# A three-stage transformer kernel: setup work of GpSimd moved to a later stage, and two more chunks of W2 split in two parts

## The chip, the cores and the metric

One core of one Trainium2 chip runs the whole kernel. The metric is the device time of one execution in microseconds (us); before the change its median over three runs is 899.06 us. TensorE is called PE here, VectorE DVE, ScalarE ACT, GpSimd POOL and SyncE SP, as in the profile.

## What is computed

The input x has 32 sequences of 256 rows with 128 channels. Three blocks follow each other:

```python
x = x + 0.5 * ffn(layernorm(x))
x = x + attention(layernorm(x))
x = x + 0.5 * ffn(layernorm(x))
```

`ffn` normalises its input once more, takes softmax probabilities over 8 experts from it, and mixes the experts' outputs. Expert 0 has the clean weights W1, b1, W2, b2, the other seven share one perturbed copy, so only two experts are computed:

```python
k = max(1, int(n * 0.05)); s = sort(abs(w).ravel()); bot, top = s[k-1], s[n-k]
tier = where(abs(w) >= top, -1, where(abs(w) <= bot, 1, 0))
w_perturbed = w + 0.8 * w * tier
y_e = gelu(x @ W1_e + b1_e) @ W2_e + b2_e          # e = clean, perturbed
out = p[0] * y_clean + (1 - p[0]) * y_perturbed
```

`attention` is causal linear attention with 16 heads of 8 channels: q and k are projected to 64 relu features a head (`proj`), the products of query and key features are masked with a lower triangle, multiplied with the values, and divided by their row sums plus 1e-6.

## The kernel before, in words

**Tiles.** The 8192 rows are 16 tiles (NT) of 512 rows. All of x stays in SBUF. Each engine has its own hand-written program; they are tied together by semaphores alone, so the order of the instructions on each engine is exactly the order in the code, and an engine that waits holds up all that stands behind it.

**Stages.** (1) The clean tiles: for each tile the clean expert of the first ffn (`clean_body` on each engine), interleaved with a bisection for the two thresholds of W1 and W2, bit by bit, two bits a tile. DVE compares (L915) and updates the found bits (L973), PE counts, ACT copies the counts. (2) The perturbed tiles (`perturbed_body`): the perturbed expert for the 16 tiles. A DVE cast and subtraction (`split_again`, L992 and L994) split the tile's normalised rows in a rounded part and a rest, and PE's first hidden product of the tile waits for them (`xnT_split_again`). (3) Attention (`attn_body`). (4) The last ffn (`ffn_body`), with both experts, 4 chunks of the hidden width each, thus K2 = 8 chunks k a tile, k = 0 to 3 clean, 4 to 7 perturbed.

**Split products.** Where a matrix product is split, each operand is a rounded part (type fp32r) and a rest, and three products are summed: high by high, high by low, low by high (`mm3`). In the last stage the hidden activations of chunks 1, 2, 3, 5, 6 and 7 are split: ACT rounds them (L484, `HIGH_ACT`), and the rest is a subtraction on POOL for chunks 1 and 7 (L739) and on DVE for chunks 2, 3, 5 and 6 (L1138). PE then runs L1541, L1542 and L1543 for the chunk. Chunks 0 and 4 are not split: there PE runs one float32 product (L1545), which stands in the trace as two instructions.

**DVE in a tile of the last stage:** statistics of the next tile's rows (L927, L933), four small operations on the router's logits (L1152 to L1155, behind PE's transposition L1566), the rest of chunk 2, `normalise` (L982), `add_expert` (L1004), the rests of chunks 3 and 5, the split of the next tile's rows (L992, L994), the rest of chunk 6, `probabilities`, `add_expert`.

**POOL in a tile of the last stage:** `rstd_pow` behind DVE's statistics, the rest of chunk 1 (L739), the powers of two of the logits (L749, `pow`), `second_norm`, the rest of chunk 7.

**POOL in the clean tiles.** In each tile `rstd_pow` and `second_norm` (L720 to L730), which DVE waits for. Behind single tiles stand setup steps for later stages: the two value buffers `v_aug` are zeroed (L822 and L824, behind tiles 3 and 4), the attention constants are made (`attention_constants`, behind tile 5), `bv_wide` is filled (L830, tile 6), the feature weights are rounded (L834, tile 7) and their rest is formed (L837, tile 8), and the rest of the query and key weights is formed (L841, tile 9). DVE turns a row of the attention constants into a column (`delta_col`, L1302 and L1304) between its clean tiles 12 and 13.

**Order at the border of stages 1 and 2 on POOL:** b1 perturbed, then the two operations on all logits (L865, L867), then b2 perturbed, ending with the memset L870. After it POOL has only three small norms and a shift until the attention. The parts of the feature weights are placed by two DMAs of SP that wait for L837; nothing that SP has to do in stages 1 and 2 stands behind them.

The functions that the change touches follow.

## Time and profile before

| | us |
|---|---|
| median of 3 runs | 899.06 |
| lowest, highest | 898.92, 899.57 |
| the profiled execution, its own time | 898.77 |
| its span in the trace | 896.5 |
| PE busy | 871.8 (97%) |
| DVE busy | 681.5 (76%) |
| ACT busy | 571.9 (64%) |
| POOL busy | 359.9 (40%) |

The span is the time from the first to the last instruction of the trace; 2.27 us of the profiled execution lie around it. Busy time is the sum over an engine's instructions. The weight loads of PE (PEld) overlap its products. The granted clock of PE is 1.00, its upper level (2.4 GHz), in all of the stages. The stages lie at about 10 to 162 us (clean), 162 to 276 us (perturbed), 276 to 667 us (attention) and 667 to 896.5 us (last ffn).

### The profile page before, as it was taken

What the parts mean: (1) busy time and instruction counts of PE and PEld (TensorE: products, weight loads), DVE (VectorE), ACT (ScalarE), POOL (GpSimd) and SP (SyncE); (2) the same over time, 40 slices, a digit from 0 to 9 for tenths busy, and PEclk for the clock granted to TensorE, in tenths of its full rate; (3) what the DMA queues carried; (4) which work ended last, traced back from release to release, by engine and by line L of the source; (5) the groups of instructions that cost most, each with busy time, mean ns of one, the idle gap of its engine ahead of it and who ended that gap; (6) DMA issues with size and microseconds to landing.
All of it is one profiled execution on the core that took longest, in us unless ns stands there. A gap on an engine that the chain in (4) does not pass through costs nothing.

```text
span 896.5 us, 24979 instructions
## 1 busy us (share of the span) xinstructions
PE 871.8 (97%) x8466; PEld 625.0 (70%) x8466; DVE 681.5 (76%) x1923; ACT 571.9 (64%) x1075; POOL 359.9 (40%) x475
## 2 busy tenths in 40 slices
PE   5999999999999999999999999999999999999997
PEld 3655565566666777777877777777876677777775
DVE  6888988855476778888777778788769777777775
ACT  3655566655456666666665666666556777787785
POOL 5455554200001124221221122222118888888884
PEclk9999999999999999999999999999999999999999
DMA  9100000000004444444433334444410000000000
GB/s 230 25 1 2 12 2 1 1 0 0 0 0 97 118 119 103 112 117 117 108 98 97 98 98 110 117 99 113 119 38 21 14 23 14 21 23 12 23 23 24
DMA packets 46799, 52.70 MB, mean 59 GB/s; under 512 B 8032, under 2 KB 25952, under 8 KB 46752
## 3 DMA queue, kind: packets, MB, share of 16 engines
q1 hardware_dynamic: 45456, 52.06, 22.4%
q8 instruction: 30, 0.49, 0.2%
q10 hardware_dynamic: 1296, 0.01, 0.1%
q14 instruction: 17, 0.14, 0.1%
HBM read 5.58 MB, written 4.19 MB: 11 GB/s over the span
## 4 chain that ended last, share of the span: by engine, by line
PE 88%; DVE 5%; ACT 4%; issue 1%; POOL 1%; DMA 0%; POOLq 0%; DVEq 0%; SPq 0%; ACTq 0%
PE bank L1629 14%; PE bank L1662 7%; PE bank L1640 6%; PE bank L1477 6%; PE bank L1382 6%; PE bank L1429 5%; PE bank L1384 5%; PE bank L1383 5%; PE bank L1610 5%; PE bank L1665 3%; PE bank L1545 3%; PE bank L1377 3%; PE bank L1541 2%; PE bank L1543 2%; PE bank L1542 2%; PE bank L1602 2%
## 5 line engine op out<-in xcount | busy, mean ns | idle before, releaser
L1192 DVE TENSOR_TENSOR aw<-bank,causal 128x512 f32<-128x512 f32 x256 | 159.0, 682 | 46.7 <-PE bank L1629 45.7
L1629 PEld LDWEIGHTS bank<-qf,kf 64*128 64x128 f32 x2048 | 122.6, 187 | 19.3 <-issue 6.7
L1629 PE MATMUL bank<-qf,kf 64*128 64x128 f32 x2048 | 134.7, 278 | 1.2 <-DVE kf L1242 1.0
L594 ACT COPY aw<-bank 128x512 f32<-128x512 f32 x128 | 68.7, 589 | 76.2 <-PE bank L1640 76.2
L577 ACT ACTIVATE qf<-bank 128x512 f32<-128x512 f32 x128 | 69.3, 594 | 50.7 <-PE bank L1610 50.7
L749 POOL TENSOR_TENSOR ez<-two,z 128x32 f32<-128x32 f32 x16 | 93.9, 5866 | 8.0 <-DVE z L1155 8.0
L768 POOL TENSOR_TENSOR anTl<-xnT,anTh 128x512 fp32r<-128x512 f32 x14 | 17.9, 1281 | 197.0 <-ACT anTh L616 197.0
L720 POOL TENSOR_TENSOR var_eps<-mean_var,eps_tile 128x4 f32<-128x4 f32 x48 | 10.0, 208 | 194.7 <-DVE mean_var L933 194.7
L1662 PE MATMUL bank<-aw,v_aug 128*32 128x256 f32 x1024 | 80.2, 385 | 0.0
L1429 PE MATMUL bank<-qf,w_clean 128*128 128x512 f32 x128 | 68.8, 622 | 0.0
L1640 PE MATMUL bank<-qf,kf 64*128 64x128 f32 x1024 | 68.1, 272 | 0.0
L469 ACT ACTIVATE qf<-bank,b_clean 128x512 f32<-128x512 f32 x64 | 44.1, 689 | 31.4 <-PE bank L1384 31.4
L1138 DVE TENSOR_TENSOR qk_stack<-qf,qk_stack 128x512 fp32r<-128x512 f32 x64 | 44.8, 699 | 24.0 <-ACT qk_stack L484 23.5
L1640 PEld LDWEIGHTS bank<-qf,kf 64*128 64x128 f32 x1024 | 62.7, 188 | 0.0
L1477 PE MATMUL bank<-qf,w_perturbed 128*128 128x512 f32 x128 | 60.5, 592 | 0.4 <-ACT qf L505 0.4
L484 ACT CAST qk_stack<-qf 128x512 fp32r<-128x512 f32 x96 | 59.4, 618 | 1.6
L1209 DVE RECIPROCAL rden<-den 128x128 f32<-128x128 f32 x64 | 57.6, 923 | 0.6 <-DMA ctxv<-ctxT 0.6
L1242 DVE TENSOR_SCALAR kf<-bank 128x512 f32<-128x512 f32 x64 | 43.4, 678 | 19.1 <-PE bank L1610 17.0
L505 ACT ACTIVATE qf<-bank,b_perturbed 128x512 f32<-128x512 f32 x64 | 43.7, 688 | 20.8 <-PE bank L1384 19.8
L505 ACT ACTIVATE qf<-bank,b_clean 128x512 f32<-128x512 f32 x64 | 44.0, 687 | 18.4 <-PE bank L1425 16.8
L469 ACT ACTIVATE qf<-bank,b_perturbed 128x512 f32<-128x512 f32 x64 | 44.0, 688 | 18.1 <-PE bank L1384 18.1
L782 POOL TENSOR_TENSOR ctxnT<-ctxv,rden 128x512 f32<-128x512 f32 x15 | 19.3, 1284 | 87.2 <-DVE rden L1209 87.2
(245 smaller groups left out, 2167.1 us busy)
## 6 DMA issues: line engine op xcount, KB each, us to landing
qk_stack<-qk_high SPq DMA_DIRECT2D x128, 128.0 KB, 2.7
qk_stack<-qk_low SPq DMA_DIRECT2D x128, 128.0 KB, 2.7
den<-ctxT SPq DMA_DIRECT2D x32, 128.0 KB, 2.0
ctxv<-ctxT SPq DMA_DIRECT2D x32, 128.0 KB, 2.0
out_x<-x_all SPq DMA_DIRECT2D x16, 256.0 KB, 2.3
x_all<-in_L_attn_x SPq DMA_DIRECT2D x7, 512.0 KB, 6.9
x_all<-in_L_attn_x SPq DMA_DIRECT2D x2, 256.0 KB, 5.2
w_clean<-in_L_ffn_W SPq DMA_DIRECT2D x2, 256.0 KB, 5.4
```

What stands on the lines that cost most here:

```text
L469: nc.scalar.activation(hid[k % 4][:, :], H_BANK[k % 3][:, :], ACT.Gelu_apprx_tanh, bias=b1c[e][:, c:c + 1]).then_inc(hid_ready, 1)
L484: nc.scalar.copy(hidh[k % 4], hid[k % 4][:, :]).then_inc(high_act, 1)
L505: nc.scalar.activation(hid[k][:, :], (PH_BANK[k] if e else H_BANK[k % 2])[:, :], ACT.Gelu_apprx_tanh, bias=b1c[e][:, k:k + 1]).then_inc(hi ...
L577: nc.scalar.activation(dst[2 * (g % 2) + y][:, :], src[y][:, :], ACT.Relu).then_inc(feat_ready, 1)
L594: nc.scalar.copy(aw[g % 2][:, :, e, :, P:S], CROSS_BANK[e][:, :].rearrange("p (b y t) -> p b y t", b=NSEQ, y=2)).then_inc(cross_ready, 1)
L749: nc.gpsimd.tensor_tensor(ez[:, :, :], two[:, :, :], z[:, :, :], ALU.pow).then_inc(ez_ready, 1)
L1192: V.tensor_tensor(blocks, DIAG_BANK[b][e][:, :].rearrange("p (y k t) -> p y k t", y=2, k=2), causal[:, :].unsqueeze(1).unsqueeze(1).to_bro ...
L1429: mm(Y_BANK[0][:, :], w2[0][:, k, :], hid[k][:, :], start=(k == 0), stop=(k == FC - 1)).then_inc(hid_used, 1)
L1477: mm(PY_BANK[:, :], w2[1][:, k, :], hid[k][:, :], start=start, stop=stop).then_inc(hid_used, 1)
L1629: last = mm(DIAG_BANK[b][e][:, at:at + P], k[rows, cols], q[rows, cols], start=True, stop=True)
L1640: last = mm(CROSS_BANK[e][:, at:at + P], k[rows, b * S:b * S + P], q[rows, b * S + P:(b + 1) * S], start=True, stop=True)
L1662: mm(C_BANK[rows, b * S:(b + 1) * S], keys, scored[:, 0:S], start=(y == 0 and b == 0), stop=False, tile_position=(0, j * VW), skip_group_c ...
```

## The change

Three things are done. On POOL the setup steps leave the clean tiles and stand in one block behind the memset L870 (in the perturbed tiles), in this order: rounding of the feature weights, their rest, the rest of the query and key weights, the two memsets of `v_aug`, the attention constants, `bv_wide`. POOL's loop over the clean tiles then begins at 3 instead of 10. On DVE the wait for `bv_wide` and the two `delta_col` operations move from the clean tiles to the place ahead of the perturbed tile NT-2. In the last stage chunks 0 and 4 are split as the others are, except in the first tile: ACT rounds them, DVE forms their rest, PE runs three products instead of the float32 one. The rest of chunk 0 stands on DVE between the statistics and the logits, that of chunk 4 behind that of chunk 3.

```diff
-        HIGH_ACT, HIGH_DVE, LOW_POOL, LOW_DVE = (1, 2, 3, 5, 6, 7), (), (1, 7), (2, 3, 5, 6)
+        WHOLE, LOW_POOL, LOW_DVE = (0, 4), (1, 7), (0, 2, 3, 4, 5, 6)
+
+        def split_count(u, k, some, first):
+
+            skipped = sum(1 for w in WHOLE if w in some and (w < k or not first))
+            return len(some) * u + some.index(k) + 1 - skipped
...
@@ ACT, ffn_body
-                    if k in HIGH_ACT:
+                    if not (first and k in WHOLE):
                         act.wait_ge(hid_ready, K2 * t + k + 1)
                         nc.scalar.copy(hidh[k % 4], hid[k % 4][:, :]).then_inc(high_act, 1)
...
@@ POOL
             clean_body(2)
             matrix_scaled(1, w2)
-            clean_body(3)
-            nc.gpsimd.memset(v_aug[0][:, :, :], 0.0).then_inc(late_step, 1)
-            clean_body(4)
-            nc.gpsimd.memset(v_aug[1][:, :, :], 0.0).then_inc(late_step, 1)
-            clean_body(5)
-            attention_constants()
-            clean_body(6)
-            pool.wait_ge(late_loaded, 16 * N_LATE)
-            for r in range(SUB):
-                nc.gpsimd.tensor_copy(bv_wide[:, r, :].rearrange("p (y o c) -> p y o c", y=2, o=SETS),
-                                      bv_rows[:, :].rearrange("p (o y c) -> p y o c", y=2, o=SETS)).then_inc(bv_ready, 1)
-            clean_body(7)
-            pool.wait_ge(proj_loaded, 16 * N_PROJ)
-            nc.gpsimd.tensor_copy(proj_parts[:, :], proj_copies[:, :].bitcast(F32)).then_inc(proj_rounded, 1)
-            clean_body(8)
-            pool.wait_ge(proj_rounded, 1)
-            nc.gpsimd.tensor_tensor(proj_copies[:, :], proj_copies[:, :].bitcast(F32), proj_parts[:, :].bitcast(F32),
-                                    ALU.subtract).then_inc(feat_w_ready, 1)
-            clean_body(9)
-            pool.wait_ge(setup_copied, 4)
-            nc.gpsimd.tensor_tensor(wqk_l[:, :, :], wqk_t[:, :, :], wqk_h[:, :, :].bitcast(F32),
-                                    ALU.subtract).then_inc(feat_w_ready, 1)
-            with pool.Fori(10, NT - 1) as i:
+            with pool.Fori(3, NT - 1) as i:
                 clean_body(i)
...
             nc.gpsimd.memset(zeros[:, :], 0.0).then_inc(b_ready, 1)
 
+            pool.wait_ge(proj_loaded, 16 * N_PROJ)
+            nc.gpsimd.tensor_copy(proj_parts[:, :], proj_copies[:, :].bitcast(F32)).then_inc(proj_rounded, 1)
+            pool.wait_ge(proj_rounded, 1)
+            nc.gpsimd.tensor_tensor(proj_copies[:, :], proj_copies[:, :].bitcast(F32), proj_parts[:, :].bitcast(F32),
+                                    ALU.subtract).then_inc(feat_w_ready, 1)
+            pool.wait_ge(setup_copied, 4)
+            nc.gpsimd.tensor_tensor(wqk_l[:, :, :], wqk_t[:, :, :], wqk_h[:, :, :].bitcast(F32),
+                                    ALU.subtract).then_inc(feat_w_ready, 1)
+            for v in v_aug:
+                nc.gpsimd.memset(v[:, :, :], 0.0).then_inc(late_step, 1)
+            attention_constants()
+            pool.wait_ge(late_loaded, 16 * N_LATE)
+            for r in range(SUB):
+                nc.gpsimd.tensor_copy(bv_wide[:, r, :].rearrange("p (y o c) -> p y o c", y=2, o=SETS),
+                                      bv_rows[:, :].rearrange("p (o y c) -> p y o c", y=2, o=SETS)).then_inc(bv_ready, 1)
             rstd_pow(NT)
...
@@ DVE, ffn_body
                 if not last:
                     stats(n + 1, following)
+                if not first:
+                    hid_low(u, 0, first)
 
                 dve.wait_ge(z_psum, t + 1)
...
-                hid_low(u, 3)
-                if 4 in HIGH_DVE:
-                    hid_high(u, 4)
-                    hid_low(u, 4)
+                hid_low(u, 3, first)
+                if not first:
+                    hid_low(u, 4, first)
...
@@ DVE, main
-            dve.wait_ge(late_ready, 1)
-            V.tensor_tensor(delta_rows[:, :], delta_rows[:, :], ident[:, :], ALU.mult).then_inc(delta_step, 1)
-            dve.wait_ge(delta_step, 1)
-            V.tensor_reduce(delta_col[:, :], delta_rows[:, :], AX_X, ALU.add).then_inc(delta_ready, 1)
             with dve.Fori(5 + 2 * FC, NT - 1) as i:
                 clean_body(i)
...
             perturbed_body(NT - 3, to_last=2)
+            dve.wait_ge(bv_ready, SUB)
+            dve.wait_ge(late_ready, 1)
+            V.tensor_tensor(delta_rows[:, :], delta_rows[:, :], ident[:, :], ALU.mult).then_inc(delta_step, 1)
+            dve.wait_ge(delta_step, 1)
+            V.tensor_reduce(delta_col[:, :], delta_rows[:, :], AX_X, ALU.add).then_inc(delta_ready, 1)
             perturbed_body(NT - 2, to_last=1)
...
@@ PE, ffn_output
-                if k in LOW_POOL or k in LOW_DVE:
+                if not (first and k in WHOLE):
                     if k in LOW_POOL:
                         pe.wait_ge(low_pool, len(LOW_POOL) * u + LOW_POOL.index(k) + 1)
                     else:
-                        pe.wait_ge(low_dve, len(LOW_DVE) * u + LOW_DVE.index(k) + 1)
+                        pe.wait_ge(low_dve, split_count(u, k, LOW_DVE, first))
                     mm(Y_BANK[e][:, :], w2h[e][:, c, :], hidh[k % 4], start=start, stop=False)
                     mm(Y_BANK[e][:, :], w2h[e][:, c, :], hidl[k % 4], start=False, stop=False)
                     last = mm(Y_BANK[e][:, :], w2l[e][:, c, :], hidh[k % 4], start=False, stop=stop)
```

## Rows read from the trace of the kernel before

**Rows 1.** Busy time of each engine in two stretches (clean tiles; last stage)

```profile
core 0: us, PE busy (x) PEld busy (x) DVE busy (x) ACT busy (x) POOL busy (x), PEclk, DMA share, GB/s
10.00:160.00 150.00, 146.47 (x1191) 88.39 (x1192) 127.17 (x554) 91.35 (x220) 73.29 (x175) 1.00 0.12 29
690.00:745.00 55.00, 54.66 (x271) 39.69 (x270) 43.07 (x146) 42.66 (x73) 47.59 (x38) 1.00 0.07 20
```

**Rows 2.** Timeline of ACT, clean tiles: start us, us, instruction, idle time before it

```profile
42.02 0.69 ACT L541 ACTIVATE kf<-bank,b_clean 128x512 f32<-128x512 f32 x1 [0.81 <-PE bank L1429]
72.29 0.69 ACT L541 ACTIVATE kf<-bank,b_clean 128x512 f32<-128x512 f32 x1 [0.81 <-PE bank L1429]
100.25 0.69 ACT L541 ACTIVATE kf<-bank,b_clean 128x512 f32<-128x512 f32 x1 [0.81 <-PE bank L1429]
110.66 0.69 ACT L541 ACTIVATE kf<-bank,b_clean 128x512 f32<-128x512 f32 x1 [0.81 <-PE bank L1429]
138.48 0.69 ACT L541 ACTIVATE kf<-bank,b_clean 128x512 f32<-128x512 f32 x1 [0.81 <-PE bank L1429]
148.09 0.69 ACT L541 ACTIVATE kf<-bank,b_clean 128x512 f32<-128x512 f32 x1 [0.81 <-PE bank L1429]
```

**Rows 3.** Timeline of POOL and DVE, clean tiles: setup steps and DVE's update beside them

```profile
47.17 1.91 POOL L822 MEMSET v_aug<- 128x2176 f32 x1
...
88.03 1.71 POOL L834 CAST proj_parts<-proj_copies 128x1024 fp32r<-128x1024 f32 x1
88.75 1.00 DVE L973 TENSOR_TENSOR found<-found,keep 128x2 int32<-128x2 int32 x1
...
97.36 3.02 POOL L837 TENSOR_TENSOR proj_copies<-proj_copies,proj_parts 128x1024 fp32r<-128x1024 f32 x1
98.08 2.31 DVE L973 TENSOR_TENSOR found<-found,keep 128x2 int32<-128x2 int32 x1
```

**Rows 4.** Timeline of DVE and POOL at the border of the clean and perturbed tiles

```profile
162.15 0.90 DVE L992 CAST xnTh<-xnT_all 128x512 fp32r<-128x512 f32 x1 [0.33 <-PE bank L1425]
162.84 1.33 POOL L867 TENSOR_TENSOR z_all<-z_all,logit_b 128x512 f32<-128x512 f32 x1
163.08 1.64 DVE L994 TENSOR_TENSOR xnTl<-xnT_all,xnTh 128x512 fp32r<-128x512 f32 x1
```

**Rows 5.** Timeline of POOL, DVE and PE, first perturbed tiles

```profile
168.04 0.10 POOL L870 MEMSET zeros<- 128x4 f32 x1
168.12 0.69 DVE L1061 TENSOR_TENSOR z_all<-z_all,zmax_all 128x512 f32<-128x512 f32 x1
169.18 0.69 DVE L994 TENSOR_TENSOR xnTl<-xnT_all,xnTh 128x512 fp32r<-128x512 f32 x1
171.79 0.39 PE L1383 MATMUL bank<-xnTl,w1h_perturbed 128*128 128x512 f32 x1
...
179.11 0.39 PE L1383 MATMUL bank<-xnTl,w1h_perturbed 128*128 128x512 f32 x1
...
185.77 0.39 PE L1383 MATMUL bank<-xnTl,w1h_perturbed 128*128 128x512 f32 x1
```

**Rows 6.** Chain that ended last, a tile of the last stage: start us, us, what

```profile
743.60 0.86 PE bank L1545 x2
744.45 0.23 PE bank L1382
```

**Rows 7.** Waits, 683 to 890 us (15 tiles): us in total, times, longest us

```profile
ACT qf L469 <- PE bank L1384: 45.6, 60, 2.1
DVE qk_stack L1138 <- ACT qk_stack L484: 23.5, 32, 1.2
DVE z L1152 <- PE bank L1566: 18.0, 14, 2.5
```

**Rows 8.** Timeline of POOL, ACT and DVE, a tile of the last stage

```profile
744.22 5.93 POOL L749 TENSOR_TENSOR ez<-two,z 128x32 f32<-128x32 f32 x1 [0.58 <-DVE z L1155]
744.75 0.62 ACT L484 CAST qk_stack<-qf 128x512 fp32r<-128x512 f32 x1
746.84 0.68 DVE L1138 TENSOR_TENSOR qk_stack<-qf,qk_stack 128x512 fp32r<-128x512 f32 x1
```

More of the change, by code:

```diff
@@ L730, in second_norm, with hid_low, ffn_body @@
                 nc.gpsimd.tensor_tensor(dst, ratio[:, :], minus_half[:, :], ALU.pow).then_inc(rstd2_ready, 1)
-            def hid_low(u, k):
+            def hid_low(u, k, first):
                 q = K2 * (u + NT) + k
                 pool.wait_ge(hid_ready, q + 1)
-                if k in HIGH_ACT:
-                    pool.wait_ge(high_act, len(HIGH_ACT) * u + HIGH_ACT.index(k) + 1)
-                else:
-                    pool.wait_ge(high_dve, len(HIGH_DVE) * u + HIGH_DVE.index(k) + 1)
+                pool.wait_ge(high_act, split_count(u, k, range(K2), first))
                 nc.gpsimd.tensor_tensor(hidl[k % 4], hid[k % 4][:, :], hidh[k % 4].bitcast(F32),
                                         ALU.subtract).then_inc(low_pool, 1)
-            def ffn_body(u, last=False):
+            def ffn_body(u, first=False, last=False):
                 t, n = u + NT, u + 2 * NT
@@ L746, in ffn_body @@
                 for k in LOW_POOL[:-1]:
-                    hid_low(u, k)
+                    hid_low(u, k, first)
                 pool.wait_ge(z_ready, u + 1)
@@ L751, in ffn_body @@
                     second_norm(t + 1, n + 1, rstd2[:, :])
-                hid_low(u, LOW_POOL[-1])
+                hid_low(u, LOW_POOL[-1], first)
             def split_w2(e):
@@ L887, in _ @@
             second_norm(NT, 2 * NT, rstd2[:, :])
-            with pool.Fori(0, NT - 1) as i:
+            ffn_body(0, first=True)
+            with pool.Fori(1, NT - 1) as i:
                 ffn_body(i)
@@ L1126, in perturbed_body, with hid_low @@
                     stats(NT + 2, 2)
-            def hid_high(u, k):
+            def hid_low(u, k, first):
                 dve.wait_ge(hid_ready, K2 * (u + NT) + k + 1)
-                V.tensor_copy(hidh[k % 4], hid[k % 4][:, :]).then_inc(high_dve, 1)
-            def hid_low(u, k):
-                dve.wait_ge(hid_ready, K2 * (u + NT) + k + 1)
-                if k in HIGH_ACT:
-                    dve.wait_ge(high_act, len(HIGH_ACT) * u + HIGH_ACT.index(k) + 1)
-                else:
-                    dve.wait_ge(high_dve, len(HIGH_DVE) * u + HIGH_DVE.index(k) + 1)
+                dve.wait_ge(high_act, split_count(u, k, range(K2), first))
                 V.tensor_tensor(hidl[k % 4], hid[k % 4][:, :], hidh[k % 4].bitcast(F32),
@@ L1156, in ffn_body @@
                                 ALU.subtract).then_inc(z_ready, 1)
-                if 2 in LOW_DVE:
-                    hid_low(u, 2)
+                hid_low(u, 2, first)
                 if not last:
@@ L1170, in ffn_body @@
                     ctx_multiplied(NT - 1, SUB * NT)
-                hid_low(u, 5)
+                hid_low(u, 5, first)
                 if not last:
@@ L1176, in ffn_body @@
                         split_xnT(n + 1, anTh, anTl)
-                if 6 in LOW_DVE:
-                    hid_low(u, 6)
+                hid_low(u, 6, first)
                 probabilities(t, ez[:, :, :])
@@ L1530, in ffn_hidden, with ffn_output @@
                 mm3(H_BANK[k % 3][:, :], w1h[e][:, c, :], w1l[e][:, c, :], high, low).then_inc(hid_psum, 1)
-            def ffn_output(u, k):
+            def ffn_output(u, k, first=False):
                 e, c = divmod(k, FC)
@@ L1584, in ffn_body @@
                         y_transposed(t, 0)
-                    ffn_output(u, k - 3)
+                    ffn_output(u, k - 3, first)
                 if last:
```

3 lines of the change are left out of this document (removed).

## The prediction, made before the change was run

> **What bounds the kernel now.** I first read the busy time by stage. In the clean tiles and in the last stage PE is busy 98 and 99% of the time at a granted clock of 1.00, DVE 85 and 78%, POOL 49 and 87% [rows 1]. So PE sets the pace in both, and what helps is fewer PE microseconds, or fewer moments in which another engine makes PE late. The second view is a mark that comes once in each clean tile, ACT's copy L541 [rows 2]: its distances show which tiles are longer than the others. The third is what POOL and DVE do side by side in those tiles [rows 3]. For the last stage I read the chain that ended last and the waits [rows 6, 7].
>
> The profiled execution took 898.77 us, 0.29 under the median of 899.06; the sum is made against its trace and then laid on the median.
>
> **Clean tiles: what goes.** The three tiles from 72.29 to 100.25 hold only `bv_wide`, the rounding L834 and the start of L837, and take 27.96 us, 9.32 each; the three from 110.66 to 138.48 take 9.27 each [rows 2]. The three from 42.02 to 72.29 hold the two `v_aug` memsets and the attention constants and take 30.27, so 30.27 - 3 x 9.32 = 2.31 too much. The tile from 100.25 to 110.66 takes 10.41, 1.09 too much: in it DVE's update L973, two numbers wide, lasted 2.31 us and ended at 100.39, when POOL's L837 ended (97.36 + 3.02 = 100.38) [rows 3]. DVE stands still while that POOL instruction reads and writes. The tile from 138.48 to 148.09 takes 9.61, 0.34 over 9.27; DVE's two `delta_col` operations lie there. Removed: 2.31 + 1.09 + 0.34 = **3.74 us**. Bounds: nothing, if PE's own work already fills these tiles, and 3.9, if the base is 9.27 throughout. I take 3.74, as the base tiles have the same DVE and PE work. The clean tiles' norms on POOL stay, and lose only what stood in front of them.
>
> **Perturbed tiles: what comes.** POOL is free from 168.14, behind L870 [rows 5], and now starts its block there. Nothing on POOL that others need soon stands behind it; `rstd_pow(NT)` waits for statistics that come in the third perturbed tile. SP's two DMAs of the placed feature weights wait for L837 some 70 us longer and are needed only at the attention. What counts is DVE. From 168.12 it runs L1061, the cast L992 and the subtraction L994 (the split for perturbed tile 1) without a gap, to 169.87 [rows 5]. How POOL gets in between is seen just before, at 162 us: L992 ran 0.90 us, POOL's next two-input operation L867 was there before it ended, and the L994 behind it took 1.64 instead of 0.69, 0.95 more [rows 4]. So the engine that waits gets its turn when the other's instruction ends. Then: L1061 ends 168.8; POOL's rounding goes first, 1.0 us by the wait of L973 for it [rows 3], to 169.8; L992 to 170.2; POOL's subtraction, 2.3 us by the 2.31 of L973 [rows 3], to 172.5; L994 to 173.1. PE's first product that reads this split is at 171.79, and one product of 0.23 [rows 6] stands ahead of it and waits with it, so PE needs the split at 171.56, 1.69 after it is ready today. PE stops for 173.2 - 171.6 = 1.6 us. Part is given back: from 171.79 to 179.11 this tile takes 7.32 us, the next 6.66 (185.77 - 179.11) [rows 5]; the 0.66 is PE's wait for ACT, which loads the tables for the exponential and back, and runs out while PE stands still. Net **+1.0 us**. Bounds: 0, if both DVE operations get ahead of POOL; and +3.1, if the steps take all of the 1.71 and 3.02 that their rows show [rows 3] and both go ahead of the cast (+2.4 net), and one 1.91 us memset [rows 3] catches the next tile's cast (+0.7, if I allow that split a room of 1.2, less than the 1.69 of this one). I take the value of the order that rows 4 show. The memsets, the constants and `bv_wide`, some 7 us of POOL by the memsets' 1.91 each and small ones behind, fall on the next tile and a half; DVE has long idle stretches there, and I cost them at nothing more. If that cover is missing, the 0.7 above is the price.
>
> The `delta_col` operations come back ahead of perturbed tile NT-2, about 0.6 us of DVE, where DVE waits for ACT's copy of the first projection anyway; I cost them at nothing, at most 0.34 as in the clean tile.
>
> **Last stage.** A chunk that isn't split costs PE 0.86 us, a product of rounded parts 0.23 [rows 6]. So three of them cost 0.69 and a chunk gets 0.17 shorter: 2 chunks x 15 tiles x 0.17 = **5.1 us** less.
>
> What must fit beside it, per tile: two ACT casts of 0.62 and two DVE subtractions of 0.68 [rows 8]. ACT waits for PE's hidden products 60 times in 15 tiles, 0.76 us on average [rows 7]; two of these waits, behind the first chunk of each expert, take one cast each. DVE waits for PE's transposed logits ahead of L1152 in 14 of the 15 tiles, 1.29 us on average, and ahead of L1138 32 times, 0.73 us [rows 7]: the rest of chunk 0 goes into the former, that of chunk 4 into the latter, ahead of chunk 5. DVE's load per tile of 207 / 15 = 13.8 us goes from 78% of that, 10.8, to 12.2. POOL loses at most one 0.68 to the rest of chunk 0, which then stands beside `rstd_pow`; in exchange POOL's rest of chunk 1 comes later and no longer falls on DVE's logits. Who is late next: DVE's `normalise` ahead of PE's transposition, the thinnest room that I see. In the one tile without the wait for the logits (14 of 15), the second, the rest of chunk 0 has no cover: between 0 and its 0.68 I take **+0.4**.
>
> POOL's power L749 runs 5.93 us from 744.22, and DVE's L1138 at 746.84 took its usual 0.68 within it [rows 8]; so that power does not hold DVE up, and the new subtraction of chunk 4, which falls there too, should cost 0.68. The Trainium skill (SBUF — State Buffer, Terms) speaks against the change at this point: the SBUF ports that DVE and GpSimd share are locked for an instruction's whole length, and the other engine blocks. With L837 and L973 the trace agrees (2.31 us), with L749 it doesn't.
>
> **Sum.** -3.74 + 1.0 - 5.1 + 0.4 = -7.44. On the profiled execution 891.3, on the median 899.06 - 7.44 = **891.6 us**.
>
> **The rivals.**
> - The block is free: DVE's two operations get ahead. For it: DVE is at work when POOL arrives. Against: rows 4. 890.6, chance 0.12.
> - The block costs its upper bound, +3.1. For it: the recorded 3.02 of L837. 893.7, chance 0.08.
> - DVE has no room in the last stage, and a tile stays as long as it is: each gain at PE turns into a wait for a rest. For it: idle time is spread over four places, and a delay anywhere reaches `normalise`. Against: the room in rows 7. 899.06 - 3.74 + 1.0 = 896.3, chance 0.12.
> - The change doesn't do what it says in the clean tiles, since PE at 98% fills them whatever POOL does. Against: the tiles of 10.41 and 9.32 differ by POOL's work. 899.06 + 1.0 - 5.1 + 0.4 = 895.4, chance 0.04.
> - Slower: DVE's rest of chunk 4 waits for POOL's power. It would be ready at 746.84 + 0.68 = 747.52 and start at 744.22 + 5.93 = 750.15, 2.63 later. DVE's tile is then 12.2 + 2.63 = 14.8 us, 1.0 over today's 13.8, and 15 tiles give +15: 899.06 - 2.7 + 15 = 911.4. It decides from the point at which a tile is longer by 2.7 / 15 = 0.18. Against: L1138 within L749 [rows 8]. Chance 0.04. This is the rule of the Trainium skill (SBUF — State Buffer, Terms) named above.
>
> **How the numbers follow.** The forecast has 0.60. A difference under 0.2% (1.8 us) can hardly be told from none. From 889.8 (a free block, the base of 9.27, no loss in the second tile) to 895.5 the range holds the forecast, both cases of the block and that of the clean tiles, 0.84 in all, less something for sizes of the forecast that I don't foresee. Even the case without room in the last stage is faster by 0.3%. So faster 0.92, same 0.04 (a half of that case's gain lost too), slower 0.04.
>
> **What would show it.** Right: the L541 marks 9.2 to 9.35 us apart in all clean tiles from the fourth; no L982 or L973 of over 1 us there, but an L994 of some 3 us near 165 us (the clean stage being 3.7 shorter), with PE idle for 1.6 ahead of the perturbed tile 1; no L1545 behind the first tile of the last stage; that stage's tiles 0.34 us shorter, DVE near 89%, its wait ahead of L1152 shrunk to a few tenths. Wrong: PE waiting for a rest (DVE L1138) or for `normalise` in every tile; an L1138 drawn out beside L749; or tiles of 10 us left in the clean stage.

## The result, and the profile after

The changed kernel takes **891.94 us** (median of 4 runs, 891.71 to 892.25); the kernel before, run beside it on the same chip, takes 899.32 (898.92 to 899.83, 4 runs). The ratio is 0.9918, with a 95% interval of 0.9903 to 0.9934. That is 7.4 us less, where 7.44 were forecast from 899.06. Part of this agreement is luck: the terms are off by 0.2 to 0.3 us each, in both directions. The experiments are about these terms.

First the head of the page of after, with the busy time of each engine:

```profile
span 890.2 us, 25226 instructions
PE 867.1 (97%) x8496; PEld 631.1 (71%) x8496; DVE 690.6 (78%) x1953; ACT 591.8 (66%) x1105; POOL 365.8 (41%) x475
```

PE is busy 4.7 us less than before, DVE 9.1 and ACT 19.9 us more, and PE's share is still 97%. Next, the windows of [rows 1] in the kernel after:

```profile
core 0: us, PE busy (x) PEld busy (x) DVE busy (x) ACT busy (x) POOL busy (x), PEclk, DMA share, GB/s
10.00:160.00 150.00, 149.27 (x1201) 90.74 (x1200) 123.47 (x554) 93.32 (x223) 63.84 (x160) 1.00 0.10 27
690.00:745.00 55.00, 54.67 (x286) 42.15 (x285) 46.90 (x160) 48.37 (x83) 50.25 (x37) 1.00 0.07 20
```

In the clean tiles PE went from 146.47 to 149.27 of 150 us and POOL lost 9.5: the stops are gone. In the last stage PE was full before and is full now; DVE went from 78 to 85%, not to the 89 of the prediction.

The timeline of ACT in the clean tiles, with the mark of [rows 2] (L541 is L546 now):

```profile
43.08 0.69 ACT L546 ACTIVATE kf<-bank,b_clean 128x512 f32<-128x512 f32 x1 [0.81 <-PE bank L1415]
...
117.37 0.69 ACT L546 ACTIVATE kf<-bank,b_clean 128x512 f32<-128x512 f32 x1 [0.81 <-PE bank L1415]
154.33 0.69 ACT L546 ACTIVATE kf<-bank,b_clean 128x512 f32<-128x512 f32 x1 [0.81 <-PE bank L1415]
```

From 43.08 to 154.33 these are 12 tiles: four of 9.24 us, four of 9.32 to 9.34 (from 80.04 to 117.37), four of 9.24. Nothing of 10 us is left.

The same kind of mark stands in every tile of the perturbed stage and of the last one, so the whole difference between the two profiled executions can be laid out by marks:

| stretch | before | after | difference |
|---|---|---|---|
| start to the first clean mark | 23.18 | 24.24 | +1.06 |
| first to last clean mark (15 distances) | 141.55 | 137.49 | -4.06 |
| to the first perturbed mark | 7.09 | 7.08 | -0.01 |
| perturbed tile 1 (first distance) | 7.27 | 8.49 | +1.22 |
| on to the first mark of the last stage | 500.41 | 500.42 | +0.01 |
| last stage, first distance (second tile) | 15.24 | 15.51 | +0.27 |
| last stage, the 14 distances behind it | 191.26 | 186.55 | -4.71 |
| behind the last mark | 10.5 | 10.42 | -0.08 |
| span | 896.5 | 890.2 | -6.3 |

Another 0.53 us lie outside the span (2.27 before, 1.74 after). The first line has no term in the prediction: 1.06 us at the very start, where the two programs do the same work. Without it the lines add up to -7.36.

**Perturbed tile 1.** The timelines of POOL, DVE and PE, in the order of the prediction's argument (L1057 is L1061 of before, L988 is L992, L990 is L994):

```profile
165.08 1.04 POOL L853 CAST proj_parts<-proj_copies 128x1024 fp32r<-128x1024 f32 x1
166.20 2.68 POOL L855 TENSOR_TENSOR proj_copies<-proj_copies,proj_parts 128x1024 fp32r<-128x1024 f32 x1
168.84 0.90 POOL L858 TENSOR_TENSOR wqk_l<-wqk_t,wqk_h 128x256 fp32r<-128x256 f32 x1
...
165.11 1.55 DVE L1057 TENSOR_TENSOR z_all<-z_all,zmax_all 128x512 f32<-128x512 f32 x1
166.59 2.57 DVE L988 CAST xnTh<-xnT_all 128x512 fp32r<-128x512 f32 x1
169.19 1.09 DVE L990 TENSOR_TENSOR xnTl<-xnT_all,xnTh 128x512 fp32r<-128x512 f32 x1
...
170.34 0.50 PE L1368 MATMUL bank<-xnTh,w1h_perturbed 128*128 128x512 f32 x1 [1.64 <-DVE xnTl L990]
```

The two engines take turns, instruction by instruction. But POOL was one step earlier than forecast: its rounding L853 began 0.03 us ahead of L1057 and made that one wait (1.55 instead of 0.69), the subtraction L855 then fell on the cast L988 (2.57 instead of 0.42) and the rest of the query and key weights L858 on L990 (1.09 instead of 0.69). The prediction had L1057 free, the cast behind the rounding and L990 behind the subtraction. The stop of PE is 1.64 us in the row, 1.6 in the prediction.

**Last stage.** The waits from 680 to 884 us, beside [rows 7] (us in total, times, longest us; L469 is L474, L1138 is L1127, L1152 is L1141):

```profile
ACT qf L474 <- PE bank L1370: 20.6, 45, 2.2
DVE qk_stack L1127 <- ACT qk_stack L489: 18.5, 25, 1.2
DVE z L1141 <- PE bank L1552: 7.0, 14, 1.3
...
PEld bank L1363 <- DVE xn L978: 0.3, 1, 0.3
```

The reserve ahead of the logits shrank from 18.0 to 7.0 us, that of ACT from 45.6 to 20.6, and hardly any of it has turned into a wait of PE. In the second tile its weight loads waited for POOL's rest of chunk 1 (L1527, 0.3 us) and for a normalised tile (L1363, 0.3); neither wait stands in before. In the last tile PE waited 0.5 us for POOL's rest. The chain that ended last shows how one chunk now looks (start us, us, what); instead of the two 0.86 of [rows 6] there are three products per chunk:

```profile
736.07 0.23 PE bank L1527
736.30 0.23 PE bank L1528
736.53 0.23 PE bank L1529
```

And the timelines of DVE and POOL in a tile of this stage, the place of the slower rival:

```profile
730.78 2.07 DVE L1127 TENSOR_TENSOR qk_stack<-qf,qk_stack 128x512 fp32r<-128x512 f32 x3
...
740.21 1.28 DVE L1144 TENSOR_TENSOR z<-z,zmax 128x32 f32<-128x32 f32 x1
...
728.17 5.92 POOL L751 TENSOR_TENSOR ez<-two,z 128x32 f32<-128x32 f32 x1
...
740.14 1.30 POOL L741 TENSOR_TENSOR qk_stack<-qf,qk_stack 128x512 fp32r<-128x512 f32 x1
```

Three rests of chunks, 2.07 us for the three, run inside POOL's power of 5.92. POOL's subtraction L741 does hold DVE: L1144, 0.19 us long otherwise, took 1.28 beside it, here and in 5 more of 14 tiles.

### The profile page after: what moved, and what is told of

It is laid out like the page before. It is cut to its first block, busy times and chain, and to the rows that moved or that the text cites. A ratio compares the mean times of both kernels' runs of the same rounds, so it can differ in the third digit from the quotient of the medians.

```text
span 890.2 us, 25226 instructions
## 1 busy us (share of the span) xinstructions
PE 867.1 (97%) x8496; PEld 631.1 (71%) x8496; DVE 690.6 (78%) x1953; ACT 591.8 (66%) x1105; POOL 365.8 (41%) x475
## 4 chain that ended last, share of the span: by engine, by line
PE 89%; DVE 4%; ACT 4%; issue 1%; POOL 1%; DMA 0%; POOLq 0%; SPq 0%; DVEq 0%; ACTq 0%
PE bank L1615 14%; PE bank L1648 7%; PE bank L1415 6%; PE bank L1626 6%; PE bank L1463 6%; PE bank L1368 6%; PE bank L1370 5%; PE bank L1369 5%; PE bank L1596 5%; PE bank L1527 3%; PE bank L1651 3%; PE bank L1363 3%; PE bank L1529 3%; PE bank L1528 3%; PE bank L1407 2%; PE bank L1588 2%
## 5 line engine op out<-in xcount | busy, mean ns | idle before, releaser
L725 POOL TENSOR_TENSOR var_eps<-mean_var,eps_tile 128x4 f32<-128x4 f32 x48 | 15.0, 313 | 189.1 <-DVE mean_var L929 189.1
L489 ACT CAST qk_stack<-qf 128x512 fp32r<-128x512 f32 x126 | 78.0, 619 | 2.5
L1127 DVE TENSOR_TENSOR qk_stack<-qf,qk_stack 128x512 fp32r<-128x512 f32 x94 | 64.2, 698 | 19.8 <-ACT qk_stack L489 18.5
L510 ACT ACTIVATE qf<-bank,b_perturbed 128x512 f32<-128x512 f32 x64 | 44.0, 689 | 21.7 <-PE bank L1370 20.6
L474 ACT ACTIVATE qf<-bank,b_clean 128x512 f32<-128x512 f32 x64 | 44.2, 691 | 19.1 <-PE bank L1370 18.5
L726 POOL TENSOR_TENSOR rstd<-var_eps,minus_half 128x4 f32<-128x4 f32 x48 | 51.2, 1068 | 3.8
```

The lines of the kernel that those rows point to most:

```text
L489: nc.scalar.copy(hidh[k % 4], hid[k % 4][:, :]).then_inc(high_act, 1)
L510: nc.scalar.activation(hid[k][:, :], (PH_BANK[k] if e else H_BANK[k % 2])[:, :], ACT.Gelu_apprx_tanh, bias=b1c[e][:, k:k + 1]).then_inc(hi ...
L1127: V.tensor_tensor(hidl[k % 4], hid[k % 4][:, :], hidh[k % 4].bitcast(F32), ALU.subtract).then_inc(low_dve, 1)
```

## The experiments

Line numbers shift by a few from kernel to kernel; the names of the tiles tell which instruction it is. Four theories were open: that the parts of the change add up by marks; that the loss in tile 1 comes from POOL's order beside the split, and not from the amount of its work; that a clean tile of 10 us comes from one long instruction of POOL that DVE waits out; and that DVE has room left in the last stage. Times are medians with their range and number of runs. The kernel before, run beside them, took 899.38 (`only_last`, `only_move`, `chunk0`, `waits`), 899.46 (`sub_pieces`, `memset_whole`, `memset_pieces`, `waits_scaled`) and 899.66 (one run; `after_again`, `extra1`, `extra3`, `no_pow`).

### One half each: only_last and only_move

`only_last` undoes the whole move (POOL's steps and `delta_col` are back between the clean tiles) and keeps the split of chunks 0 and 4. `only_move` has the old last stage and keeps the move.

```diff
+            clean_body(3)
+            nc.gpsimd.memset(v_aug[0][:, :, :], 0.0).then_inc(late_step, 1)
...
+            with pool.Fori(10, NT - 1) as i:
...
```

```diff
-        WHOLE, LOW_POOL, LOW_DVE = (0, 4), (1, 7), (0, 2, 3, 4, 5, 6)
+        HIGH_ACT, HIGH_DVE, LOW_POOL, LOW_DVE = (1, 2, 3, 5, 6, 7), (), (1, 7), (2, 3, 5, 6)
...
```

> The kernel before with the last stage's part alone (chunks 0 and 4 split but in the first tile), GpSimd's setup steps left in the clean tiles. My theory: the two parts are independent and add up. The profile after shows tiles of the last stage of 13.35 us instead of 13.69 and 0.3 us lost in its second tile, so this kernel should be 4.4 to 4.7 us faster than the kernel before, about 894.8. Rival, the parts interact (the clean tiles' gain is needed for the gain behind, or the other way): then the two parts alone don't add up to 7.4 within 0.5.

> The kernel before with GpSimd's setup steps and DVE's delta column moved, the last stage as before. Theory: 4.0 us gained in the clean tiles, 1.2 lost at the first perturbed tile, so 2.8 us faster, about 896.4; PE idle for 1.6 us ahead of the second perturbed tile; every clean tile 9.24 to 9.34 us. Rival, PE fills the clean tiles anyway: no gain there and 1.2 us slower.

`only_last`: 894.64 us (893.89 to 894.86, 4 runs), ratio 0.9947 (0.9930 to 0.9963). Its clean marks are those of before, tile 1 takes 7.26, the second tile of the last stage 15.52, those behind it 13.36. `only_move`: 896.65 us (896.0 to 896.92, 6 runs), ratio 0.9970 (0.9957 to 0.9982); clean marks as after, tile 1 at 8.47, last stage 15.25 and 13.69. So the two halves add up: 0.53% and 0.30% make 0.83%, and both together measure 0.82%. Neither changes the stage of the other.

### One chunk of two: chunk0

Chunk 0 is split, chunk 4 isn't; the move stays.

```diff
-        WHOLE, LOW_POOL, LOW_DVE = (0, 4), (1, 7), (0, 2, 3, 4, 5, 6)
+        WHOLE, LOW_POOL, LOW_DVE = (0,), (1, 7), (0, 2, 3, 5, 6)
+        ROUNDED = (0, 1, 2, 3, 5, 6, 7)
...
```

> The changed kernel with chunk 0 split and chunk 4 not split in all tiles. Theory: each split chunk is worth 0.17 us of PE, so a tile of the last stage takes 13.52 us, and the kernel is 14 or 15 times 0.17 = 2.5 us slower than the changed one, about 894.5. Rival, the gain comes from one chunk alone (the other one's rest makes PE wait): a tile of 13.35 or of 13.69.

895.0 us (894.77 to 895.39, 4 runs), ratio 0.9953 (0.9936 to 0.9969). A tile takes 13.69 with neither chunk split, 13.52 to 13.56 with chunk 0 and 13.36 with both. Over the 14 distances behind the first that is 0.16 and 0.17 per chunk, against the 0.17 of the forecast. The first distance takes 15.52 with one chunk and 15.51 with both, against 15.24, so the loss there comes with chunk 0, whose rest has no cover in that tile. Chunk 4 of that tile lies behind its mark: from there to ACT's next copy into `kf`, that of the perturbed expert, it is 7.12 us in before, 7.14 in `chunk0` and 6.95 in after.

### The block held back: waits

The same work in the same place, but POOL waits for DVE's splits: the rounding for that of perturbed tile 1, the rest of the query and key weights for the next, the constants for the third.

```diff
+            pool.wait_ge(xnT_split_again, 2)
             pool.wait_ge(proj_loaded, 16 * N_PROJ)
...
+            pool.wait_ge(xnT_split_again, 3)
             pool.wait_ge(setup_copied, 4)
...
+            pool.wait_ge(xnT_split_again, 4)
             attention_constants()
```

> The changed kernel with GpSimd's block held back: its rounding and subtraction of the feature weights wait for DVE's split for the perturbed tile 1, the next three steps for the split for tile 2, the rest for the split for tile 3. Theory: the 1.2 us at the first perturbed tile come from GpSimd's cast and subtraction getting ahead of DVE's cast and subtraction; then they are gone and the first two perturbed marks are 7.27 us apart as before, not 8.49: about 890.7. Rival 1, any place for these instructions in the perturbed tiles costs about as much: the loss moves to a later tile and the time stays at 891.9. Rival 2, the loss is the tables that ACT loads: the distance stays 8.49.

**889.89 us** (889.6 to 890.9, 4 runs), ratio 0.9899 (0.9883 to 0.9916), the lowest median of all, 2 us under after; as the intervals of the two overlap, the marks decide. The timelines of DVE and POOL in it:

```profile
164.68 0.42 DVE L991 CAST xnTh<-xnT_all 128x512 fp32r<-128x512 f32 x1
165.13 0.69 DVE L993 TENSOR_TENSOR xnTl<-xnT_all,xnTh 128x512 fp32r<-128x512 f32 x1
...
167.58 1.95 DVE L1068 TENSOR_TENSOR etot_all<-esum_all,ez_all 128x64 f32<-128x64 f32 x1
...
165.89 1.04 POOL L854 CAST proj_parts<-proj_copies 128x1024 fp32r<-128x1024 f32 x1 [1.81 <-DVE xnTl L993]
167.01 2.39 POOL L856 TENSOR_TENSOR proj_copies<-proj_copies,proj_parts 128x1024 fp32r<-128x1024 f32 x1
```

The split runs at its own speed, and tile 1 takes 7.27 as before the change: the whole 1.22 is back. POOL's subtraction still catches DVE, now at L1068 (1.95 us; the same operation takes 0.29 in after), but for that one nobody waits in time. So the loss was one of order, not of work. The spans of the two profiled executions differ by 2.3 us: 1.22 are this, 1.05 the start (first mark 23.19 against 24.24).

### Shorter pieces of POOL's subtraction: sub_pieces

```diff
-            nc.gpsimd.tensor_tensor(proj_copies[:, :], proj_copies[:, :].bitcast(F32), proj_parts[:, :].bitcast(F32),
-                                    ALU.subtract).then_inc(feat_w_ready, 1)
+            for i in range(8):
+                piece = slice(i * P, (i + 1) * P)
+                last = nc.gpsimd.tensor_tensor(proj_copies[:, piece], proj_copies[:, piece].bitcast(F32),
+                                               proj_parts[:, piece].bitcast(F32), ALU.subtract)
+            last.then_inc(feat_w_ready, 1)
```

> The changed kernel with GpSimd's subtraction of the feature weights in eight instructions of 128 columns, nothing held back. Theory: what DVE's cast waited for behind the rounding (2.57 us) was the one instruction of 1024 columns; with pieces of about 0.3 us DVE gets in between, its split for perturbed tile 1 ends some 2 us sooner, and the first two perturbed marks are 7.3 to 7.6 us apart instead of 8.49. Rival (DVE gets no turn while GpSimd has instructions queued): 8.3 to 8.6.

One run, 891.15 us; tile 1 takes 7.27, the next 7.39 instead of 6.66. The timelines of DVE and POOL:

```profile
166.30 0.67 DVE L991 CAST xnTh<-xnT_all 128x512 fp32r<-128x512 f32 x1
...
173.23 2.15 DVE L991 CAST xnTh<-xnT_all 128x512 fp32r<-128x512 f32 x1 [0.29 <-PE bank L1373]
...
165.91 4.38 POOL L857 TENSOR_TENSOR proj_copies<-proj_copies,proj_parts 128x128 fp32r<-128x128 f32 x8
...
170.97 3.77 POOL L864 MEMSET v_aug<- 128x2176 f32 x2
```

With pieces of 128 columns the cast is held 0.25 us instead of 2.15, since the turn comes after each piece. But POOL's block now takes longer (4.38 us for the pieces instead of 2.68), its second memset of 2176 columns reaches the cast of the next tile (2.15 instead of 0.42), and that tile loses 0.73. This is the 0.7 that the prediction named as the price of a missing cover.

### One long instruction among the clean tiles: memset_whole and memset_pieces

The first memset of `v_aug` goes back behind clean tile 3: once whole (2176 columns), once in eight pieces of 272.

```diff
+            clean_body(3)
+            nc.gpsimd.memset(v_aug[0][:, :, :], 0.0).then_inc(late_step, 1)
+            with pool.Fori(4, NT - 1) as i:
...
```

```diff
+            for s in range(SUB):
+                for lo in range(0, VROW, VROW // 2):
+                    last = nc.gpsimd.memset(v_aug[0][:, s, lo:lo + VROW // 2], 0.0)
+            last.then_inc(late_step, 1)
...
```

> The changed kernel with the memset of the first value buffer back in the clean tiles, behind tile 3, in one piece. Theory: that memset made the tile 0.86 us longer in the kernel before (10.10 instead of 9.24), since DVE's normalisation waits for it; here one clean distance is 10.1 again and the others 9.24 to 9.34. Rival: a tile gets longer only where several setup steps follow each other; then 9.24.

> As memset_whole, but the same columns are zeroed by eight memsets of 272 columns. Theory (DVE waits for the one GpSimd instruction that is under way, and gets in between two): DVE waits for a piece of about 0.3 us each time it comes, so that the distance falls from 10.1 to 9.3 to 9.6. Rival (what costs is GpSimd's time at this place, however it is cut): it stays at 10.1 or grows, as eight instructions take longer than one.

One run each: 893.3 and 891.64 us. The tile with the memset takes 10.10 us whole and 9.30 in pieces, its neighbours 9.24. The timelines of DVE and POOL, first whole:

```profile
49.23 1.54 DVE L979 TENSOR_SCALAR xn<-x_all,mean_var,rstd 128x128 f32<-128x128 f32 x1
49.48 1.29 DVE L963 SCALAR_TENSOR_TENSOR trial<-keep,bits,found 128x2 int32<-128x2 int32 x1
...
48.79 1.91 POOL L824 MEMSET v_aug<- 128x2176 f32 x1
```

then in pieces:

```profile
48.37 0.47 DVE L982 TENSOR_SCALAR xn<-x_all,mean_var,rstd 128x128 f32<-128x128 f32 x1
48.62 0.22 DVE L966 SCALAR_TENSOR_TENSOR trial<-keep,bits,found 128x2 int32<-128x2 int32 x1
...
47.92 2.65 POOL L826 MEMSET v_aug<- 128x272 f32 x8
```

Whole, the normalise L979 and the trial L963 are held until the memset ends (48.79 + 1.91 = 50.70; L979 ends at 50.77). In pieces POOL needs 0.74 us more, DVE almost nothing, and the tile gives back 0.80 of 0.86. So it is the length of the single instruction that costs, and the move isn't the only cure.

### Both cures: waits_scaled

`waits`, and POOL's scaling of the weights in the first tiles in four pieces each.

```diff
-                nc.gpsimd.tensor_scalar(scaled[g][:, :], w[0][:, :, :].rearrange("p c f -> p (c f)"), SCALE, None,
-                                        ALU.mult).then_inc(scaled_ready, 1)
+                for c in range(FC):
+                    last = nc.gpsimd.tensor_scalar(scaled[g][:, c * P:(c + 1) * P], w[0][:, c, :], SCALE, None, ALU.mult)
+                last.then_inc(scaled_ready, 1)
...
```

> The kernel with the waits, and GpSimd's two multiplications of the weights by 0.8 (behind clean tiles 1 and 2) in four pieces each. Theory: the clean distance of 9.60 that is left in all kernels comes from the second of them, which DVE's normalisation waits for; in pieces it falls to 9.24 to 9.4, the kernel is 0.2 to 0.35 us faster than the one with the waits, about 889.6, hardly to be told from it by the time but by the marks. Rival: 9.60 has another cause (a DVE step of this tile) and stays.

The first two distances go from 9.24 and 9.60 to 9.30 and 9.39, 0.15 us less together. The time doesn't follow: 890.75 us (890.59 to 891.09, 4 runs), ratio 0.9906 (0.9889 to 0.9922), whose interval overlaps that of `waits`. In the profiled execution the first mark stands at 24.29, against 23.19 in `waits`. So the gain of 0.15 is seen by marks and lost in the start, whose spread is larger.

### Is the start a matter of the execution: after_again

The kernel after, unchanged.

> The kernel after, unchanged, executed and profiled once more. In the profiles so far the first mark of the clean tiles stood between 23.18 and 24.79 us, on kernels whose code is the same up to there. Theory, that offset belongs to the single execution: the first mark here differs by over 0.3 us from 24.24, and the distances between marks behind it are the same within 0.05 us. Rival, it belongs to the kernel as built: the first mark stands within 0.15 us of 24.24.

One run, 891.03 us, span 889.3. The first clean mark stands at 23.41 instead of 24.24; behind it every distance agrees within 0.02 us (9.24, 9.59, 9.25, ... ; 8.49; 15.52, 13.35). The span differs by 0.9 and the first mark by 0.83. So one and the same kernel starts up to 0.8 us sooner or later, and the +1.06 of the table is no cost of the change.

The rows also show where it comes from. PE's product L1407, twice in after and then once in `after_again`:

```profile
16.86 0.77 PE L1407 MATMUL bank<-xnTh,w1h_clean 128*128 128x512 f32 x1
19.43 0.48 PE L1407 MATMUL bank<-xnTh,w1h_clean 128*128 128x512 f32 x1
...
16.54 0.48 PE L1407 MATMUL bank<-xnTh,w1h_clean 128*128 128x512 f32 x1
```

Up to some point products of 512 columns follow each other every 0.43 us, behind it every 0.23 to 0.24: PE works at its lower level (1.2 GHz) at first and at its upper one (2.4 GHz) then. The trace's record of the granted clock sets in, with 1.00, at 17.97 us in after, at 15.40 in `after_again` and at 15.18 in before; PE was busy without a stop from 12 us on in all three. The column PEclk reads 1.00 ahead of these points too, so here the length of the products tells, not the column. The three executions in which the clock rose first (15.18 to 15.40) have their first marks at 23.18 to 23.41, the three in which it rose last (17.97 to 18.66) at 24.24 to 24.79, and the other eight lie between, at 23.85 to 24.30. The spans of nine runs of before, 896.8 to 898.4, spread as much in one kernel. Whether a kernel as built also has a share in it, as the four runs of `waits_scaled` may hint, stays open.

### How much room DVE has: extra1 and extra3

One or three more subtractions of 512 columns in each tile of the last stage but the first, behind chunk 4's rest; nobody uses the results.

```diff
+                for spare_tile in ((rden, den, ctxv)[:1] if k == 4 else ()):
+                    V.tensor_tensor(spare_tile[:, :], hid[k % 4][:, :], hidh[k % 4].bitcast(F32), ALU.subtract)
```

> The kernel after with one more VectorE subtraction of 512 columns (0.69 us) behind the rest of chunk 4 in every tile of the last stage but the first, its result used by nobody. What is tested is how much room VectorE has left in a tile of 13.35 us now that five chunks are split there. Theory, TensorE sets the pace and VectorE has a free rest of 1.0 to 1.5 us a tile (waits ahead of the first chunk's rest 18.5 us and ahead of the normalised tile 7.0 us, over some 15 tiles): a tile stays at 13.35 to 13.45, the span within 1.5 us of the kernel after. Rival, the waits that are left are no room because the engine stands in the wrong place of the tile: each tile grows by 0.3 to 0.7, the span by 4 to 10 us.

> As with one added subtraction, but three of them (2.1 us) in each tile of the last stage but the first, with results used by nobody. Theory: the room of 1.0 to 1.5 us a tile is used up, a tile takes 13.9 to 14.4, the span is 8 to 15 us longer than after, and TensorE now waits ahead of the transpositions or the first W1 product in every tile. Rival, the wait ahead of the first rest and the elasticity between tiles hold all of it: a tile stays at 13.35 to 13.5. Other rival, the added work counts in full: 15.4 a tile, 30 us.

`extra1`, one run: 892.17 us, span 890.2, as after to the tenth, a tile 13.35 to 13.38. The added 0.68 came out of DVE's idle time alone. Its waits from 690 to 880 us:

```profile
DVE qk_stack L1127 <- ACT qk_stack L489: 10.5, 21, 1.1
DVE z L1143 <- PE bank L1554: 6.6, 13, 1.3
```

against 16.9 and 7.0 in the same window of after. `extra3`, one run: 903.32 us, span 901.6; tiles of 14.04 to 14.54, the last distance 13.72; from first to last mark it is 213.84 - 202.06 = 11.78 us longer, 0.84 for each of the 14 distances behind the first, which is unchanged. Three additions are 3 x 0.68 = 2.04 us, so DVE had, by this estimate and at this place, 2.04 - 0.84 = **1.2 us of room a tile**. Its waits show who is late then:

```profile
PEld bank L1370 <- ACT qf L474: 11.5, 12, 1.1
...
PE bank L1370 <- DVE anTl L990: 3.7, 6, 0.6
PE bank L1370 <- DVE xnTl L990: 3.6, 7, 0.9
...
PEld bank L1365 <- DVE xn L978: 0.3, 1, 0.3
```

PE waits for the split of its input behind the transposition, L990. The row that names ACT is of the same moments: each time the weight load and the product L1370 start together, 0.12 to 0.15 us behind the end of L990, while ACT's L474 had ended 0.7 to 0.9 us before. The normalised tile, which the prediction called the thinnest place, is late once, by 0.3.

### The power taken away: no_pow

POOL's power of two over the logits of the last stage is replaced by a multiplication of the same tiles; the power is left out of the computation.

```diff
-                nc.gpsimd.tensor_tensor(ez[:, :, :], two[:, :, :], z[:, :, :], ALU.pow).then_inc(ez_ready, 1)
+                nc.gpsimd.tensor_tensor(ez[:, :, :], two[:, :, :], z[:, :, :], ALU.mult).then_inc(ez_ready, 1)
```

> The kernel after with GpSimd's power of two over the expert block of the last stage replaced by a multiplication of the same tiles, so the block is some 2.5 instead of 5.9 us long; the power of two is left out of the computation. Theory, the power neither keeps VectorE out nor is on the path: a tile stays at 13.35, the span within 0.5 us of after. Rival, VectorE's instructions beside the 5.9 us block are held up and take tile time: a tile is 0.2 us or more shorter. Against both: a multiplication takes turns with VectorE as GpSimd's subtraction did, VectorE's rests beside it take over 1 us instead of 0.69, and a tile is up to 0.2 us longer.

One run, 898.17 us, span 896.2, against 891.94 and 890.2 of after (891.03 and 889.3 in `after_again`): with 5.3 us less work on POOL in each tile (this instruction takes 0.6 us there on average, 5.87 in after) the kernel is **6 us slower**. Tiles take 13.36 to 14.27 instead of 13.36. All theories missed the size: the first had said 13.35, the third, whose sign was right, at most 0.2 more. The groups of instructions from 690 to 880 us, in `no_pow`:

```profile
L1013 DVE SCALAR_TENSOR_TENSOR prob<-esum,erec 128x4 f32<-128x4 f32 x14 | 15.8, 1132 | 0.0
```

and in after:

```profile
L1013 DVE SCALAR_TENSOR_TENSOR prob<-esum,erec 128x4 f32<-128x4 f32 x14 | 2.2, 155 | 0.0
```

L1013, four numbers wide, went from 155 to 1132 ns. The timelines of both kernels tell why. (The tile's mark is that of the table.) In after POOL comes out of its power and the norms behind it 3.06 us after the tile's mark, and only then starts its rest L741, which runs beside DVE's update L1000 and doesn't slow it (1.13 us for four, as without it). Without the power POOL stands ready and starts L741 as soon as ACT has rounded, at 2.52, and there it falls on L1013:

```profile
723.34 1.29 DVE L1013 SCALAR_TENSOR_TENSOR prob<-esum,erec 128x4 f32<-128x4 f32 x1
724.90 1.12 DVE L1000 SCALAR_TENSOR_TENSOR x_all<-bank,prob,x_all 128x128 f32 x4 [0.27 <-DVE prob L1013]
...
723.32 1.30 POOL L741 TENSOR_TENSOR qk_stack<-qf,qk_stack 128x512 fp32r<-128x512 f32 x1 [4.41 <-ACT qk_stack L489]
```

The update, the statistics and POOL's next norm all come 1.3 us later behind the mark, and PE's weight loads, which never waited for POOL's rests from 690 to 880 us in after, wait for them 11 times there, 4.4 us in all (the row of PE is of three of the same moments), and 8 times for a normalised tile, 2.8 us (once, 0.3, in after):

```profile
PEld bank L1527 <- POOL qk_stack L741: 4.4, 11, 0.9
PE bank L1527 <- POOL qk_stack L741: 1.9, 3, 0.6
```

The last stage grew by 6.4 (208.48 against 202.06 between first and last mark). No kernel of its own tested this chain, but the trace holds a test of it. In two tiles L1013 got ahead of POOL's rest:

```profile
751.31 1.34 POOL L741 TENSOR_TENSOR qk_stack<-qf,qk_stack 128x512 fp32r<-128x512 f32 x1 [4.40 <-ACT qk_stack L489]
751.33 0.15 DVE L1013 SCALAR_TENSOR_TENSOR prob<-esum,erec 128x4 f32<-128x4 f32 x1
```

These two tiles (marks at 748.79 and 803.89) take 13.36 us, as in after, and PE waits in neither for a rest or a normalised tile. The 11 others between the second mark and the last but one, in which L1013 took 1.29, all take 13.72 to 14.27. So the hold of L1013 decides, and the missing power by itself neither costs nor gains. In three of the tiles of 14.25 to 14.27 POOL's rest of chunk 1 also falls on a rest of DVE and takes 1.82 instead of 1.30. What the run shows, then, is that POOL's power, 5.9 us long, holds nobody up, and that its length keeps POOL's short subtraction off DVE's path.

## Why the prediction held, and where it didn't

- **The sum.** -7.44 forecast, -7.38 between the medians, -7.36 by marks without the start. By marks the clean tiles gave 0.32 us more than forecast, tile 1 cost 0.22 more and the last stage gave 0.18 less; these nearly cancel, and that the sum is off by only 0.08 is luck. One bound of the range was also added up wrong: the case named for 889.8 gives 899.06 - 3.9 - 5.1 = 890.1. Nothing hangs on it.
- **PE sets the pace.** Right in both stages. In the last one it still holds with 1.2 us of DVE's room left per tile (`extra1`, `extra3`).
- **Clean tiles, -3.74 forecast, -4.06 by marks** (-0.86, -0.86 and -0.83 for the three steps, -1.07 for the subtraction, -0.37 for `delta_col`, -0.07 in one tile between). The base was too long: a tile without a POOL step takes 9.24 in the places of the memsets, not 9.32. The mechanism, an engine held for the length of one instruction of the other, is what `memset_pieces` shows.
- **Perturbed tile 1, +1.0 forecast, +1.22 measured.** The stop of 1.6 us (1.64 in the row) was right by its size, but for the wrong order, so its size is partly luck: which DVE instruction waits for which of POOL was off by one, as POOL came 0.03 us ahead of L1057. Three holds (0.86, 2.15 and 0.40, together 3.4) stood where two were forecast (1.0 and 2.3, together 3.3). The part given back was mis-sized too: 0.66 forecast, 1.64 - 1.22 = 0.42 measured.
- **The memsets behind it, 0 forecast.** Right for this order. With `sub_pieces` their cover is gone, and the price is 0.73, as the 0.7 named.
- **`delta_col` ahead of the perturbed tile NT-2, 0 forecast.** From tile 2 of that stage to the first mark of the last one the difference is 0.01.
- **Last stage, -5.1 and +0.4 forecast, -4.71, -0.08 and +0.27 measured.** A tile is 0.336 shorter on average, 2 x 0.17. The -5.1 counts 30 chunks; 28 of them lie in the 14 distances behind the first, chunk 4 of the last tile lies behind the last mark, and chunk 0 of the second tile in the +0.27. So the loss in the second tile was 0.27 + 0.17 = 0.44, near the +0.4 of the forecast, and the 30 chunks gave 4.71 + 0.08 + 0.17 = 4.96.
- **DVE's load, 89% forecast, 85% measured.** Over 14 whole tiles DVE's busy time went from 144.3 to 154.0 us, 0.7 a tile, where the two rests alone cost 1.36. The added rests cost what was forecast, but POOL's rest of chunk 1 falls on DVE's logits less. In before L1153 was held in all 14 tiles, and it and L1155 took 16.8 + 2.7 us; in after their successors L1142 and L1144 take 3.1 + 9.2, held once and six times, 0.5 a tile less. The prediction had named this (the rest "no longer falls on DVE's logits") but left it out of the load, and it still falls on them in 7 of the 14 tiles. The wait ahead of L1152 (now L1141) is 0.5 us a tile, 7.0 by 14.
- **Who is late next.** Wrong where DVE gets more work (`extra3`): there it is the split L990, in 13 tiles, not `normalise`, once. `normalise` is late by 0.3 us in the second tile of after too, and in 8 tiles of `no_pow`.
- **The rivals.** No room in the last stage: refuted by the tiles of 13.36 and by `extra1`. Clean tiles unaffected: refuted by the marks. A free block: what it describes is `waits`, with 7.27 in tile 1. The upper bound of 3.1: not seen. The slower one, a rest that waits out POOL's power: three rests ran within it at 0.69 each. The rule of the Trainium skill (SBUF — State Buffer, Terms), by which the ports that DVE and GpSimd share are locked for the whole instruction and the other engine blocks, was named there. The trace agrees with it for POOL's memset and subtractions (1.54 for a normalise beside a memset of 1.91, 2.57 for a cast beside 2.68). With the power it doesn't agree: three rests with both inputs in SBUF ran inside it. DVE's update L1000, with one input in PSUM, ran at its 1.13 beside a subtraction of 1.30. That agrees with the Trainium skill (SBUF — State Buffer, Who interferes with whom), by which a DVE instruction with at most one input in SBUF, outside its two-port modes, does not contend with GpSimd.
- **The start.** Not in the sum at all. It moves by 0.8 us between two executions of one kernel, more than the +0.4 that the prediction gave to the second tile, and it moves with the point at which PE's clock rises. That the granted clock is at its upper level in all stages, as said ahead of the prediction, thus holds only from 15.2 us on in before, not from 10.

## What to carry to other kernels

Where two engines take turns, the cost is set by the length of the other's single instruction and by what stands behind the one that is held: first ask which instruction is met and who waits for it, then hold the setup work back with a wait (1.22 us here), or cut it in pieces (0.8 of 0.86). A long instruction that holds nobody can still be what keeps a short one in a harmless place, so shortening an engine off the critical path needs the same timeline reading as lengthening one. And where terms are below 1 us, add them up by marks in the trace, since the start of the execution moves by as much: there the length of PE's first products shows when its clock rose.

## What was not expected of the hardware

- Taking 5.3 us of POOL work out of every tile made the kernel 6 us slower (`no_pow`).
- POOL's power of 5.9 us lets DVE's subtractions of 512 columns run at 0.69 each within it, while a POOL subtraction of 1.30 draws a DVE instruction of 0.15 out to 1.29.
- Eight memsets of 272 columns take POOL 2.65 us instead of 1.91, and the DVE instructions beside them 0.47 and 0.22 instead of 1.54 and 1.29.
- The first clean mark of one kernel stood at 24.24 in one execution and at 23.41 in another, with all distances behind it the same within 0.02 us; PE's clock had risen at 17.97 us in the one and at 15.40 in the other.
